# A new order of turns ahead of causal attention, row halves for its first group, and ScalarE tables loaded by the program

### Which function is being tuned?

```python
# x: (128, 64, 64, 64). Three layers, all float32.
# A. tokenizer: 4x4 patches; q from the patch mean, k and v from its 16 pixels
attn = softmax(einsum('bhpd,bhpnd->bhpn', ln(mean) @ Wq.T * scale, k)); h = mean + (attn @ v) @ proj_w.T + proj_b
# B. linear attention on layernorm(h)
q2, k2 = normalised squares of centred q and k
h = h + (v + (q2 @ (k2.T @ v)) / sqrt(N)) @ W_out + b_out
# C. causal attention on layernorm(h), which is u
r = rmsnorm(u) * ln1_w                       # u, r: tokens x 64
q, k, v = r @ wq.T, r @ wk.T, r @ wv.T       # 4 query heads, 2 key heads of 16
q = q * cos + rotate_half(q) * sin;  k = k * cos + rotate_half(k) * sin
att = softmax(where(causal, q @ k.T / 4, -1e30));  x1 = u + (att @ v) @ wo.T
# D. eight experts, the best two of each token
out = sum(weights[:, e] * (silu(f @ w1[e].T) * (f @ w3[e].T)) @ w2[e].T);  h = h + x1 + out
```

### Which lines change?

It has three parts. (1) `second_schedule` mixes the pieces of b and c: c's set-up and statistics come between b's pieces, where before two whole steps of c alternated with two whole steps of b. c's own set-up is moved as well: GpSimd clears QH and `w_img` at piece 3 of step -1, and the scaling of `w_in` and the filling of `w_img` are done by ScalarE (at pieces 5 of step -2 and 9 of step -1), no longer by VectorE ahead of everything. (2) For group 0, the query and key projections read rows 0 to 63 and 64 to 127 of `w_in` and of URT, two matmuls of 64 rows into two banks together; the later groups keep `w_img`, which is padded with zeros to 128 rows.

```diff
+class Functions:
+    LOGARITHM_EXPONENTIAL, ROOT, SILU = 6, 3, 18
+    def __init__(self, nc):
+        self.nc, self.loaded = nc, None
+    def load(self, number):
+        if self.loaded != number:
+            self.loaded = number
+            self.nc.scalar.add_instruction(mybir.InstLoadActFuncSet(
+                act_func_set_id=number, name=self.nc.get_next_instruction_name(), engine=mybir.EngineType.Activation))
...
+            functions.load(Functions.LOGARITHM_EXPONENTIAL)
             nc.scalar.activation(LNQ[:], pM[:, 256:512], ACT.Ln, bias=eps[:]).then_inc(S["lnq_ready"], 1)
...
-        for h in range(4):
-            nc.gpsimd.memset(QH[h][:], 0.0).then_inc(S["heads_cleared"], 1)
+        def clear():
+            for h in range(4):
+                nc.gpsimd.memset(QH[h][:], 0.0).then_inc(S["heads_cleared"], 1)
+            nc.gpsimd.memset(w_img[:], 0.0).then_inc(S["weights_cleared"], 1)
...
+        def scale_weights():
+            act.wait_ge(S["consts_loaded"], 64)
+            for a, b in ((384, 448), (0, 128), (128, 256), (256, 384)):
+                nc.scalar.activation(w_in[:, a:b], wsb[:, C_W["w_in"] + a:C_W["w_in"] + b], ACT.Copy,
+                                     scale=w("ln1_w", 1)).then_inc(S["prep_act"], 1)
...
+        def weights_of_images():
+            act.wait_ge(S["weights_cleared"], 1)
+            act.wait_ge(S["prep_act"], 4)
+            for i in range(2):
+                r = slice(64 * i, 64 * i + 64)
+                nc.scalar.activation(w_img[r, i], w_in[r, 0:384], ACT.Copy).then_inc(S["images_ready"], 1)
...
     def tensor(pe):
         pe.wait_ge(S["consts_loaded"], 64)
-        pe.wait_ge(S["prep_act"], 3)
-        pe.wait_ge(S["prep_dve"], 7)
...
+        def project_both(which, done):
+            for dst, r in ((pB, slice(0, 64)), (pA, slice(64, 128))):
+                last = nc.tensor.matmul(dst[:], w_in[r, 128 * which:128 * which + 128], URT[r, :], start=True, stop=True)
+            last.then_inc(S[done], 2)
...
+                if t == -1:
+                    if n == 3:
+                        use_v(0)
+                        first_queries()
+                    if n == 7:
+                        first_keys()
+                    if n == 9:
+                        first_key_sines()
...
     def vector(dve):
         dve.wait_ge(S["consts_loaded"], 64)
-        for a, b in ((0, 128), (128, 256), (256, 384), (384, 448)):
-            nc.vector.tensor_scalar(w_in[:, a:b], wsb[:, C_W["w_in"] + a:C_W["w_in"] + b], w("ln1_w", 1), None,
-                                    ALU.mult).then_inc(S["prep_dve"], 1)
-        dve.wait_ge(S["prep_dve"], 4)
-        nc.vector.memset(w_img[:], 0.0).then_inc(S["prep_dve"], 1)
-        dve.wait_ge(S["prep_dve"], 5)
-        for i in range(2):
-            r = slice(64 * i, 64 * i + 64)
-            nc.vector.tensor_copy(w_img[r, i], w_in[r, 0:384]).then_inc(S["prep_dve"], 1)
...
 def second_schedule():
-    parts = ["b"] * 3 * (4 - EARLY_GROUPS) + ["c"]
-    parts += ["c"] * c_slots + ["b"] * 3 + ["c"] * c_slots + ["b"] * 3
-    parts += ["c"] * c_slots + ["d"] + ["c"] * (3 * c_slots - 6 + 9) + ["d"] * d_units
+    parts = ["b"] * 3 + ["c"] + ["b"] * 2 + ["c"] * 5 + ["b"]
+    parts += ["c"] * 9 + ["b"] * 2 + ["c"] * 3 + ["b"] + ["c"] * 4 + ["b"] * 2 + ["c"] * 3
+    parts += ["c"] * 2 + ["b"] + ["c"] * (c_slots - 2) + ["d"] + ["c"] * (3 * c_slots - 6 + 9) + ["d"] * d_units
```

More of the change, by code:

```diff
@@ L88, with tokenize_phase @@
 VALUE_LAG = 6
-def tokenize_phase(nc, ctx, sem, S, banks, early_tiles, x, wpack, cpack, h1):
+def tokenize_phase(nc, functions, ctx, sem, S, banks, early_tiles, x, wpack, cpack, h1):
     def sb(name, shape, dt=F32):
@@ L798, in linear_attention_weights, with linear_attention_phase @@
                  tiles={"w_all": w_all, "bias": bias, "w_out16": w_out16, "ident": c("ident", 128), "ones": c("ones", 1)})
-def linear_attention_phase(nc, sem, banks, tile, weights, tokens, h1, h2):
+def linear_attention_phase(nc, functions, sem, banks, tile, weights, tokens, h1, h2):
     w_all, bias, w_out16, ident, ones = (weights[n] for n in ("w_all", "bias", "w_out16", "ident", "ones"))
@@ L960, in roots @@
                 wait(act, "rstd_ready", t)
+                functions.load(Functions.ROOT)
                 nc.scalar.activation(SD1[:], V1[:], ACT.Sqrt, bias=eps[:]).then_inc(S["sd1_ready"], 1)
@@ L1182, in linear_attention_phase, with causal_attention_phase @@
     return Stage(None, gpsimd, scalar, tensor, vector, signals=S)
-def causal_attention_phase(nc, ctx, sem, banks, wpack, cpack, H2, before, flat_loaded):
+def causal_attention_phase(nc, functions, ctx, sem, banks, wpack, cpack, H2, before, flat_loaded):
     def sb(name, shape, dt=F32):
@@ L1241, in causal_attention_phase @@
     pYT = banks[3]
-    names = ("consts_loaded prep_act prep_dve prep_pool heads_cleared "
+    names = ("consts_loaded prep_act prep_pool heads_cleared weights_cleared images_ready "
              "hsq_ready sums_ready m2_ready v0_ready v1_ready ve_ready rv_ready mu2_ready nm_ready rs_ready "
@@ L1347, in step @@
                     rms_normalise(t + 1, (u + 1) % 4)
+                if n == 3 and t == -1:
+                    clear()
                 if n == 7 and has(t + 2):
@@ L1360, in scalar @@
     def scalar(act):
[L1361 to L1365, removed]
+        def scale_weights():
[3 more added lines that the diff above has]
+                                     scale=w("ln1_w", 1)).then_inc(S["prep_act"], 1)
+            nc.scalar.activation(ident_b[:], c("ident", 128), ACT.Copy).then_inc(S["prep_act"], 1)
+            for k, half in enumerate(mask_raw):
+                nc.scalar.activation(mask_b[:, k], half[:], ACT.Copy).then_inc(S["prep_act"], 1)
+            act.wait_ge(S["prep_pool"], 4)
+        def weights_of_images():
[4 more added lines that the diff above has]
+                nc.scalar.activation(w_img[r, i], w_in[r, 0:384], ACT.Copy).then_inc(S["images_ready"], 1)
         def squares(t, u):
@@ L1449, in step @@
                     copy_probs(t, u, n - 3)
-                if n == 4 and has(t + 2):
+                if n == (2 if t == -1 else 4) and has(t + 2):
                     squares(t + 2, (u + 2) % 4)
+                if n == 5 and t == -2:
+                    scale_weights()
+                if n == 9 and t == -1:
+                    weights_of_images()
                 if n == 4 and has(t - 2):
@@ L1470, in scores @@
             if t == 0 and n == 0:
+                pe.wait_ge(S["prep_act"], 7)
                 pe.wait_ge(before["ht_ready"], GROUPS)
@@ L1546, in use_ut @@
             wait(pe, "ks_ready", 2 * t)
+            wait(pe, "kc_ready", 2 * t)
             transpose_four(pB, UR[u % 2], "ut_mm")
         def use_v(t):
+            if t == 0:
+                pe.wait_ge(S["prep_act"], 4)
             pe.wait_ge(S["urt_ready"], t + 1)
             wait(pe, "kc_ready", 2 * t)
+            wait(pe, "ks_ready", 2 * t)
             wait(pe, "rl_ready", t - 2)
@@ L1559, in project, with first_queries, first_keys, first_key_sines @@
             nc.tensor.matmul(dst[:], w_img[:, i, 128 * which:128 * which + 128], URT[:], start=True, stop=True).then_inc(S[done], 1)
+        def project_both(which, done):
+            for dst, r in ((pB, slice(0, 64)), (pA, slice(64, 128))):
+                last = nc.tensor.matmul(dst[:], w_in[r, 128 * which:128 * which + 128], URT[r, :], start=True, stop=True)
+            last.then_inc(S[done], 2)
+        def first_queries():
+            pe.wait_ge(S["vt_ready"], 1)
+            project_both(0, "q_mm")
+        def first_keys():
+            pe.wait_ge(S["qc_ready"], 2)
+            project_both(1, "k_mm")
+        def first_key_sines():
+            pe.wait_ge(S["kc_ready"], 2)
+            project_both(2, "k_mm")
         def use_q0(t):
+            if t == 1:
+                pe.wait_ge(S["images_ready"], 2)
             project(pB, 0, 0, "q_mm")
@@ L1625, in step @@
                     use_ft(t - 1)
-                for m, use in ((3, use_v), (3, use_q0), (4, use_q1), (6, use_k0), (7, use_ks0), (8, use_k1), (9, use_ks1)):
-                    if n == m and has(t + 1):
-                        use(t + 1)
+                if t == -1:
[6 more added lines that the diff above has]
+                        first_key_sines()
+                elif has(t + 1):
+                    for m, use in ((3, use_v), (3, use_q0), (4, use_q1), (6, use_k0), (7, use_ks0), (8, use_k1), (9, use_ks1)):
+                        if n == m:
+                            use(t + 1)
                 yield
@@ L1722, in rotate_query @@
         def rotate_query(t, u, i):
-            dve.wait_ge(S["q_mm"], 2 * t + (i + 1))
+            dve.wait_ge(S["q_mm"], 2 * t + (2 if t == 0 else i + 1))
             for loaded in heads_loaded:
@@ L1729, in key_cos @@
         def key_cos(t, i):
-            dve.wait_ge(S["k_mm"], 4 * t + (1 if i == 0 else 3))
```

(32 more changed lines are left out.)

### What does the profiler show before the change?

The page is one execution under the profiler, slowest core; times in us unless marked ns, Lnnn a source line. Parts: engine busy times, 40 slices in busy tenths (PEclk is TensorE's granted clock), DMA queues, the critical chain, the costliest instruction groups (busy, mean ns, idle before and its releaser), DMA issues. The chain is left out here.

```text
span 571.9 us, 11272 instructions; the slowest of 8 cores (567.6 to 571.9 us)
## 1 busy us (share of the span) xinstructions
PE 472.5 (83%) x4064; PEld 282.7 (49%) x4076; DVE 387.1 (68%) x735; ACT 315.7 (55%) x704; POOL 275.0 (48%) x254
## 2 busy tenths in 40 slices
PE   1797988988987785835699899999766889999997
PEld 0343544554543444624386778778542334444443
DVE  2655888988989786793649677696755584545553
ACT  3776677777745443612256648668664433434442
POOL 0046675566401421664144546465647266656541
PEclk9999999999999795855889899999986999999999
DMA  8970043140000001000121003016700416776510
GB/s 230 341 252 2 2 148 107 46 148 1 2 2 1 2 1 64 27 1 1 38 77 30 10 8 67 1 38 141 144 4 0 103 34 148 142 160 131 120 31 19
DMA packets 17943, 40.39 MB, mean 71 GB/s; under 512 B 6880, under 2 KB 7136, under 8 KB 16864
## 3 DMA queue, kind: packets, MB, share of 16 engines
q1 hardware_dynamic: 17888, 39.67, 26.8%
HBM read 34.29 MB, written 1.18 MB: 62 GB/s over the span
## 5 line engine op out<-in xcount | busy, mean ns | idle before, releaser
L2090 PE MATMUL bank<-h,d_wsb 64*128 64x512 f32 x176 | 89.2, 633 | 12.6 <-DVE d_hidden L2148 9.0
L2047 ACT ACTIVATE d_silu<-bank 128x512 f32<-128x512 f32 x88 | 52.4, 597 | 78.6 <-PE bank L2091 69.9
L1297 POOL TENSOR_TENSOR c_pr<-c_pr,c_rsum 128x512 f32<-128x512 f32 x48 | 50.3, 1049 | 55.9 <-DVE c_rsum L1693 55.6
L1393 ACT ACTIVATE c_pr<-bank,c_mx 128x128 f32<-128x128 f32 (+1 forms) x128 | 52.4, 430 | 39.2 <-DVE c_mx L1686 39.1
L2091 PE MATMUL bank<-d_gate_slots,d_wsb 64*128 64x512 f32 x128 | 66.2, 639 | 0.0
L2148 DVE TENSOR_TENSOR d_more_hidden<-d_silu,bank 128x512 f32<-128x512 f32 x56 | 38.2, 686 | 34.9 <-ACT d_silu L2047 34.5
L630 DVE TENSOR_TENSOR a_prod<-bank,a_q 128x512 f32<-128x512 f32 x64 | 43.7, 684 | 15.5 <-PE bank L534 15.0
L2090 PEld LDWEIGHTS bank<-h,d_wsb 64*128 64x128 f32 x176 | 30.1, 192 | 46.3 <-DVE d_hidden L2148 18.2
L388 ACT ACTIVATE a_wbc<-bank 128x512 f32<-128x512 f32 x64 | 34.6, 593 | 31.1 <-PE bank L556 31.1
L2026 POOL TENSOR_TENSOR d_gate_slots<-h,d_gate_slots 128x512 f32<-128x512 f32 x32 | 40.9, 1289 | 13.9 <-DMA d_gate_slots<-gate_lines 13.9
L638 DVE TENSOR_TENSOR a_vw<-bank,a_wbc 128x512 f32<-128x512 f32 x64 | 43.3, 677 | 5.6 <-PE bank L538 2.8
(11 more groups left out here) (248 smaller groups left out, 1171.5 us busy)
## 6 DMA issues: line engine op xcount, KB each, us to landing
a_x<-in_x SPq DMA_DIRECT2D x4, 2048.0 KB, 12.6
d_gate_slots<-gate_lines SPq DMA_DIRECT2D x16, 512.0 KB, 9.3
a_early<-in_x SPq DMA_DIRECT2D x3, 2048.0 KB, 27.8
d_gate_slots<-gate_lines SPq DMA_DIRECT2D x16, 252.0 KB
a_early<-in_x SPq DMA_DIRECT2D x4, 512.0 KB, 10.0
c_qh<-c_qc SPq DMA_DIRECT2D x16, 128.0 KB, 2.3
h<-c_ft SPq DMA_DIRECT2D x16, 128.0 KB, 2.4
d_gate_slots<-gate_lines SPq DMA_DIRECT2D x8, 168.0 KB
```

The lines of the kernel that those rows point to most:

```text
L1297: nc.gpsimd.tensor_tensor(p, p, each(RSUM[n % 4][:, 0:segments], 512 // segments), ALU.mult).then_inc(S["probs_ready"], 1)
L1393: last = nc.scalar.activation(PR[n % 4][:, o], pS[n % 3][:, o], ACT.Exp, bias=MX[n % 3][:, b:b + 1], accum_out=SUM[n % 4][:, b:b + 1])
L2047: nc.scalar.activation(SG[k][:], pH1[own(t, n)][:], ACT.Silu).then_inc(S["silu_ready"], 1)
L2090: nc.tensor.matmul(pH1[own(t, n)][:], wsb[gate_rows, cols], F2[u][gate_rows, :], start=True, stop=True)
```

### How long did it take before?

| | before |
|---|---|
| median of 3 runs | 574.29 us (574.28 to 574.82) |
| profiled execution, own time | 573.75 us |
| its span on the slowest core | 571.9 us |
| spans of the eight cores | 567.6 to 571.9 us |
| PE busy | 472.5 us, 83% |
| DVE busy | 387.1 us, 68% |
| ACT busy | 315.7 us, 55% |
| POOL busy | 275.0 us, 48% |

### What did the forecast say?

Between 240 and 290 us it took a chain of small steps over four engines, no engine's work, to set the pace. Set-up, order, row halves and tokenizer loads: 574.3 - 8 - 6 - 1 - 2 = 557.3 us; predicted 557.5, range 549 to 566 us.

### Did it help?

Faster: a run takes 2.5% less time than it did.

The changed kernel takes 560.5 us (median of 4 runs, 558.52 to 561.07). Its ratio to the kernel before is 0.975, with a 95% interval of 0.9726 to 0.9775: some 14 us faster.

What follows compares the result with a forecast made beforehand.

Steps and rivals of the forecast that it cites:

- The set-up stands on the path: 8 us.: Before b's next step: TensorE idles 9.99 us waiting for c's weight scaling on VectorE; moving it to ScalarE gains 8 us.
- The order is worth 6 us, the row halves 1 us.: Before the first scores: mixing b's steps into c's waits gains 6 us, the row halves perhaps 1 us.
- the half I allowed it: Two steps of b, about 12 and 6 us before the first scores: about half hides under c's waits.
- The 15 us that were forecast for the first scores: First scores, at 288.22 us before the change, should come near 273 us, 15 us earlier.
- ScalarE is not the tokenizer's limit, so the loads bring 1 to 3 us.: Tokenizer: sixteen loads, 20.6 us of ScalarE, go away; PE and DVE are the limit, so 2 us is taken.
- Behind the first scores TensorE is over 90% busy, so the shift should reach the end.: After the first scores: TensorE is 90% busy and more, so the 15 us shift should reach the end.
- The way to the other side: b's pieces inside c's chain delay first scores and step 0: about 577 us; slower by over 0.2% had chance 0.03.

### Why the prediction held in sum, and which of its steps failed

**What made the kernel faster.** Two gains, and a part given back. The new order, the moved set-up and the row halves shorten the way from the tokenizer's end to the first scores from 70.4 to 58.1 us (12.3 us); one table set for logarithm and exponential, loaded once, shortens the tokenizer from 217.15 to 208.85 us (8.3 us). Of these 20.6 us, 7.65 are lost again behind the first scores: 5.05 us by table loads that the program issues behind a wait (with these moved ahead of the waits they come back), 2.6 us by b's last piece inside step 0 of c (with the old order 2.5 us come back). The measured gain is 574.29 - 560.5 = 13.8 us. The prediction said 557.5 us, with 549 to 566 us. That its sum held is luck in part: 6.3 us too little for the tokenizer met 2.7 us too much for the way to the first scores and 7.65 us lost behind them that it did not have.

**"The set-up stands on the path: 8 us."** Right in size, but only together with the new order. With the set-up put back alone the kernel took 568.95 us, 8.5 us more (7.6 us by the ratios to the kernel before). The prediction read the 8 us from the kernel before, under the old order; there the moved set-up, with the row halves, shortens the way to the first scores from 70.4 to 66.05 us, by 4.35 us. What the prediction took for VectorE's work (6.62 us of scaling weights) was largely a stall beside GpSimd's memsets, which clear tiles at the same time: with the clears of QH moved away and the scaling left on VectorE the kernel took 565.29 us, 3.7 us less than 568.95, and the scaling took 2.72 us instead of 6.27.

**"The order is worth 6 us, the row halves 1 us."** With the old order alone put back the kernel took 564.64 us, 4.1 us more: 8 us lost before the first scores, 2.5 us won back behind them. The order hides more of b than the half I allowed it, and costs something later. For the row halves, whole rows in their place, both kernels with the old set-up, gave 571.04 against 568.95 us with overlapping intervals and nearly equal spans; 1 us is neither confirmed nor refuted. The terms can't simply be added: undoing the order and undoing the set-up cost 8 and 10 us on the way to the first scores, 18 together, where the whole change brings 12.3. Each is worth less where the other is missing: the set-up 4.35 us without the new order, and the order 2.25 us (70.4 to 68.15) without the moved set-up, the row halves in both. The 15 us that were forecast for the first scores were there at an earlier point: on core 0 the transposition of group 0's normalised tokens came 15.6 us sooner after the tokenizer, and the steps from there to the first maximum took 2.4 us longer. What lengthens them was not tried.

**"ScalarE is not the tokenizer's limit, so the loads bring 1 to 3 us."** This step failed; it brought 8.3 us. A busy share says whether an engine is full, not whether it stands in the cycle. TensorE waited once per pair for two copies that ScalarE made behind its two loads, 1.65 us each time, and with the loads gone 0.43 us. So a pair takes 19.43 us instead of 20.66 us. That is 1.23 us of the loads' 2.57; the rest ScalarE now waits for TensorE. The prediction counted sixteen loads where eighteen go away, two of them in the tokenizer's last steps. The page of the kernel before had the wait, in its row of the matmuls that form patch means (line 490): 10.2 us of idle time, with ScalarE's copy as the releaser. With the automatic loads back the tokenizer's last sum was at 217.2 us again.

The Trainium skill, "ScalarE: Activation LUTs", section "Table sets: the hidden batching unit", says that one set holds both the logarithm and the exponential, so that a logarithm followed by an exponential takes one load. The trace agrees: 36 loads on core 0 became 18, and none is left inside the tokenizer's pairs.

**"Behind the first scores TensorE is over 90% busy, so the shift should reach the end."** This step failed too: 20.6 us at the first scores were 12.95 us at the end. The page's line of the kernel before does not say 90% throughout: from 400 to 472 us its digits are 7, 6, 6, 8, 8, and the start of the experts lies there. I priced the change of loads only where loads disappear and not where they stay. An automatic load stands ahead of the wait of its activation and hides in it; one written directly before the activation stands behind the wait, and its 1.283 us lengthen the chain. With the loads moved ahead of the waits the kernel took 553.9 us instead of 560.5, and the stretch from the first silu to the end fell from 155.0 to 151.05 us; in the kernel before it was 151.1. Nor had I looked at what b's last piece does between two heads of step 0: from the first to the last maximum of scores it takes 127.35 us with the new order and 124.85 us with the old.

**The way to the other side.** I named 577 us for the case that b's pieces hold up c's chain as long as before. They do hold up step 0, but by 2.5 us, against 8 us won ahead of the first scores.

### What carries over to other kernels?

Ask of every engine whether it stands in the cycle, by the wait that another engine has for it, before its busy share lets you call its work free: two loads of 1.28 us on a ScalarE that was busy 55% of the time cost 1.23 us in each of the tokenizer's pairs. Where you issue a table load yourself, put it ahead of the wait of the activation that needs it; here that was worth 6 to 7 us on top of the change. Terms that shorten one chain need not add up: here the order and the set-up's place were each worth 5.7 us less on the way to the first scores without the other. When two stages are mixed to fill a chain's gaps, measure behind the mixed part as well, since the last piece of the older stage can stand in the way of the younger one's first full step.

### What did the runs show of the hardware?

VectorE's TENSOR_SCALAR stood still beside GpSimd memsets. `c_nm`, 128x8, takes 0.16 us as a rule. It took 3.64 us where four clears of QH (3.62 us together) began at the same time, and 4.33 us where the clear of `w_img` (0.73 us) followed them; four scalings took 6.27 us beside 4.6 us of memsets and 2.72 us beside 0.99 us. Such a length is not all lost: within the 3.64 us two VectorE products that read one operand from a bank ran in their usual 1.29 us. The Trainium skill, "SBUF — State Buffer", section "Who interferes with whom", says that VectorE's tensor_scalar can use the ports that it shares with GpSimd, and that the engine that comes second then waits for the other's whole instruction. The trace agrees, and shows that this holds even for eight numbers a partition, and for more than one memset in a row.

Two matmuls on rows 0 to 63 and 64 to 127, into two banks, run side by side: four passes took 2.08 us at half the clock, and four of whole rows 3.77 us at half the clock.
